# A written-out order from the layers' last steps on, and an image's expert shares spread by two transfers

## The edit

The loops of all engines stop at step 16. What they did from there on, and the loops of the tail, are replaced by a list of calls for each engine. The computations, the buffers and the border between the two phases are as before. Three of the differences:

- Some joint work moves ahead of the border. Before, the layers' phase held the joint stage of image 0 up to the sums of keys and values. Now it also holds image 0's query output, attention and two of its four hidden products, and image 1's key norms and sums.
- In the tail, the parts of the joint stages of images 1, 2 and 3 stand in a new order among the parts of the experts.
- An image's shares are read back in two transfers, for experts 0 and 1 and for experts 2 to 7, with a semaphore for each.

TensorE in the layers' phase:

```diff
-            for s in range(STEPS):
+            for s in range(LEAVES):
-                joint(s, LEAVES + 3, J.sum_over_tokens, 0)
-                joint(s, LEAVES + 2, turn_first_image)
-                joint(s, LEAVES + 1, turn_joint_weights)
-                joint(s, LEAVES + 3, J.with_values, 0)
-                joint(s, LEAVES + 3, J.key_value_sums, 0)
-                joint(s, LEAVES + 2, J.gram_products, 0)
-                joint(s, LEAVES + 1, joint_weight_products)
...
+            scores_for_max(14, 7)
+            scores(13, 7)
+            mlp_down(12)
+            turn_maxima(14)
+            values(13, 1, 0)
+            values(13, 1, 1)
+            project_out(13)
+            scores(14, 0)
+            scores(14, 1)
+            scores_for_max(15, 0)
+            scores_for_max(15, 1)
+            scores(14, 2)
+            scores(14, 3)
+            project_values(15)
+            scores(14, 4)
+            scores_for_max(15, 2)
+            scores(14, 5)
+            values(14, 0, 0)
+            turn_second(13)
+            scores_for_max(15, 3)
+            scores(14, 6)
+            scores(14, 7)
+            scores_for_max(15, 4)
+            mlp_up(13)
+            scores_for_max(15, 5)
+            scores_for_max(15, 6)
+            values(14, 0, 1)
+            scores_for_max(15, 7)
+            mlp_down(13)
+            turn_joint_weights()
+            turn_maxima(15)
+            values(14, 1, 0)
+            values(14, 1, 1)
+            joint_weight_products()
+            scores(15, 0)
+            scores(15, 1)
+            project_out(14)
+            scores(15, 2)
+            scores(15, 3)
+            turn_first_image()
+            scores(15, 4)
+            scores(15, 5)
+            J.gram_products(0)
+            scores(15, 6)
+            scores(15, 7)
+            turn_second(14)
+            values(15, 0, 0)
+            values(15, 0, 1)
+            mlp_up(14)
+            values(15, 1, 0)
+            values(15, 1, 1)
+            J.sum_over_tokens(0)
+            mlp_down(14)
+            J.with_values(0)
+            project_out(15)
+            J.key_value_sums(0)
+            J.turn_rows(1)
+            turn_second(15)
+            J.gram_products(1)
+            mlp_up(15)
+            J.query_output(0)
+            J.attend(0)
+            J.turn_attention(0)
+            mlp_down(15)
+            J.sum_over_tokens(1)
+            J.mlp_up(0, 0)
+            J.mlp_up(0, 1)
```

VectorE in the layers' phase, from step 16 on:

```diff
+            maximum(14, 7)
+            mlp_residual(12)
+            leave_layers(0)
+            J.final_norm(0)
+            softmax_divided(13)
+            attention_residual(13)
+            maximum(15, 0)
+            maximum(15, 1)
+            second_norm(13)
+            values_with_bias(15)
+            for u in range(2, 6):
+                maximum(15, u)
+            maximum(15, 6)
+            maximum(15, 7)
+            mlp_residual(13)
+            J.joint_statistics(0)
+            copy_turned_weights()
+            leave_layers(1)
+            softmax_divided(14)
+            J.joint_norm(0)
+            J.final_norm(1)
+            copy_weight_products()
+            attention_residual(14)
+            second_norm(14)
+            J.square_norms(0)
+            J.joint_statistics(1)
+            J.over_key_norms(0)
+            J.joint_norm(1)
+            softmax_divided(15)
+            mlp_residual(14)
+            J.key_products(0)
+            attention_residual(15)
+            leave_layers(2)
+            second_norm(15)
+            J.final_norm(2)
+            J.square_norms(1)
+            J.over_query_norms(0)
+            J.over_key_norms(1)
+            J.joint_statistics(2)
+            mlp_residual(15)
```

TensorE in the tail, up to image 3's hidden products:

```diff
-            for s in STEPS:
-                stage(s - 4, turn_shares)
-                stage(s - 5, first_layer, 2, 1)
-                stage(s - 2, J.query_output)
-                stage(s - 6, second_layer, 7)
-                stage(s - 5, first_layer, 3, 0)
-                stage(s - 6, turn_back)
...
+            J.with_values(1)
+            J.mlp_up(0, 2)
+            J.mlp_up(0, 3)
+            J.key_value_sums(1)
+            J.mlp_down(0)
+            J.query_output(1)
+            J.turn_rows(2)
+            J.attend(1)
+            J.gram_products(2)
+            J.turn_attention(1)
+            turn_expert_rows(0)
+            J.mlp_up(1, 0)
+            J.mlp_up(1, 1)
+            gates(0)
+            J.mlp_up(1, 2)
+            J.mlp_up(1, 3)
+            J.mlp_down(1)
+            turn_shares(0)
+            J.sum_over_tokens(2)
+            expert_biases(0)
+            J.with_values(2)
+            J.key_value_sums(2)
+            first_layer(0, 0, 0)
+            J.turn_rows(3)
+            first_layer(0, 0, 1)
+            J.query_output(2)
+            turn_expert_rows(1)
+            J.attend(2)
+            J.gram_products(3)
+            J.turn_attention(2)
+            first_layer(0, 1, 0)
+            first_layer(0, 1, 1)
+            J.mlp_up(2, 0)
+            J.mlp_up(2, 1)
+            gates(1)
+            J.mlp_up(2, 2)
+            J.mlp_up(2, 3)
+            first_layer(0, 2, 0)
+            first_layer(0, 2, 1)
+            J.mlp_down(2)
+            J.sum_over_tokens(3)
+            first_layer(0, 3, 0)
+            first_layer(0, 3, 1)
+            J.with_values(3)
+            second_layer(0, 0)
+            first_layer(0, 4, 0)
+            first_layer(0, 4, 1)
+            J.key_value_sums(3)
+            second_layer(0, 1)
+            first_layer(0, 5, 0)
+            first_layer(0, 5, 1)
+            turn_shares(1)
+            J.query_output(3)
+            first_layer(0, 6, 0)
+            first_layer(0, 6, 1)
+            second_layer(0, 2)
+            second_layer(0, 3)
+            first_layer(0, 7, 0)
+            first_layer(0, 7, 1)
+            turn_expert_rows(2)
+            second_layer(0, 4)
+            J.attend(3)
+            gates(2)
+            second_layer(0, 5)
+            second_layer(0, 6)
+            J.turn_attention(3)
+            first_layer(1, 0, 0)
+            first_layer(1, 0, 1)
+            J.mlp_up(3, 0)
+            J.mlp_up(3, 1)
+            first_layer(1, 1, 0)
+            first_layer(1, 1, 1)
+            second_layer(0, 7)
+            J.mlp_up(3, 2)
+            J.mlp_up(3, 3)
...
```

The spread shares and the stores:

```diff
-    spread_in = [ph.sem(f"spread_in{n}") for n in range(NB)]
+    SPREAD_PARTS = ((0, 2), (2, NE))
+    spread_in = [[ph.sem(f"spread_in{k}{n}") for n in range(NB)] for k in range(2)]
-                sp.dma_start(spread[n % 2][:, :, :], weights_dram[n:n + 1].broadcast_to([128, NE, S])).then_inc(spread_in[n], 16)
+                for k, (e0, e1) in enumerate(SPREAD_PARTS):
+                    sp.dma_start(spread[n % 2][:, e0:e1, :], weights_dram[n:n + 1, e0:e1].broadcast_to([128, e1 - e0, S]))\
+                      .then_inc(spread_in[k][n], 16)
-            for s in STEPS:
-                stage(s - 3, spread_shares)
-                stage(s - 7, store)
+            spread_shares(0)
+            spread_shares(1)
+            spread_shares(2)
+            spread_shares(3)
+            store(1)
+            store(0)
+            store(2)
+            store(3)
```

```diff
 def scale_hidden(n, e, f):
     if f == 0:
-        if e == 0:
-            dve.wait_ge(spread_in[n], 16)
+        for k, (e0, _) in enumerate(SPREAD_PARTS):
+            if e == e0:
+                dve.wait_ge(spread_in[k][n], 16)
```

More of the change, by code:

```diff
@@ L656, in _ @@
                     M.turn_weights(pool, s - 2)
-                joint(s, LEAVES + 2, J.one_over_key_norms, 0)
-                joint(s, LEAVES + 2, J.add_last_bias, 1)
-                joint(s, LEAVES + 3, J.one_over_query_norms, 0)
+            pool.wait_ge(C.tail_weights, 16 * TAIL_LOADS)
+            J.final_rstd(0)
+            second_rstd(13)
+            add_mlp_bias(13)
+            J.final_affine(0)
+            J.joint_rstd(0)
+            J.final_rstd(1)
+            second_rstd(14)
+            J.final_affine(1)
+            add_mlp_bias(14)
+            J.one_over_key_norms(0)
+            J.joint_rstd(1)
+            second_rstd(15)
+            J.final_rstd(2)
+            add_mlp_bias(15)
+            J.one_over_query_norms(0)
+            J.final_affine(2)
+            J.one_over_key_norms(1)
+            J.one_over_query_norms(1)
+            J.add_last_bias(0)
+            J.joint_rstd(2)
         @block.vector
@@ L935, in _ @@
                 stage(s - 2, one_over_denominators)
+            for u in range(0, 4):
+                exponential(14, u)
+            exponential(14, 4)
+            exponential(14, 5)
+            second_scaled(13)
+            hidden(13)
+            exponential(14, 6)
+            exponential(14, 7)
+            guard(15)
+            one_over_denominators(14)
+            for u in range(0, 4):
+                exponential(15, u)
+            J.turned_rows(0)
+            exponential(15, 4)
+            exponential(15, 5)
+            exponential(15, 6)
```

(319 more changed lines are left out.)

113 lines of the change are left out of this document (8 added, 105 removed).

## What the kernel has to compute

```python
for i in range(4):                                   # "the layers"
    q, k, v = qkv(layernorm(h, ln1_w[i], ln1_b[i]))  # 8 heads of 16
    h = h + softmax(q @ k.T * scale) @ v @ proj_w[i] + proj_b[i]
    h = h + gelu(layernorm(h, ln2_w[i], ln2_b[i]) @ fc1_w[i] + fc1_b[i]) @ fc2_w[i] + fc2_b[i]
h = concatenate([layernorm(h, norm_w, norm_b), tree_text], axis=1)       # 274 x 128 an image

x = _layernorm(h)                                    # "the joint stage"
q, k, v = l2norm(x @ wq), l2norm(x @ wk), x @ wv     # 128 -> 512
kv = sum(k * v, axis=-2)
attn = (q * kv) @ wo + x
h = h + relu(attn @ w1 + b1) @ w2 + b2 + attn

x = _layernorm(h)                                    # "the experts"
weights = top-2 softmax of (x @ gate_w + gate_b), 0 for the other six
h = h + sum over 8 experts of weights[e] * (relu(x @ w1[e] + b1[e]) @ w2[e] + b2[e])
```

## Where the time went without the edit

| what | value |
|---|---|
| time, median of 3 runs | 402.45 us (400.4 to 404.11) |
| the profiled execution's own time | 405.7 us |
| its span on the slowest core (core 5) | 403.9 us |
| spans of the 8 cores | 394.9 to 403.9 us |
| mean granted TensorE clock of core 5 | 0.935 |
| busy: TensorE | 335.8 us (83%) |
| busy: VectorE | 266.0 us (66%) |
| busy: ScalarE | 207.7 us (51%) |
| busy: GpSimd | 113.2 us (28%) |

### Its profile

One profiled execution on the slowest core, in us unless ns is written; L12 is line 12 of the kernel. 1 busy time (PEld: TensorE's weight loads), 2 busy tenths in 40 slices (PEclk: granted clock), 3 DMA queues, 4 the chain that ended last, 5 costly groups with the idle time before them and its releaser, 6 DMA issues. The chain is left out here.

```text
span 403.9 us, 8514 instructions; the slowest of 8 cores (394.9 to 403.9 us)
## 1 busy us (share of the span) xinstructions
PE 335.8 (83%) x3007; PEld 280.4 (69%) x3007; DVE 266.0 (66%) x937; ACT 207.7 (51%) x429; POOL 113.2 (28%) x215
## 2 busy tenths in 40 slices
PE   0499958988998889888889878936688999998995
PEld 0498945766776767766668666724466879987994
DVE  7334357466777567767677766452238679999994
ACT  1135213577887578877778755614141353534341
POOL 5300021323545244453322332336234122010000
PEclk9999978699999899999999989885699899999999
DMA  3983532243233323212221110000000033030400
GB/s 63 135 140 69 142 100 58 87 125 91 77 104 94 95 66 80 84 42 50 63 63 47 48 32 3 2 0 1 0 2 0 3 111 114 2 112 2 140 16 14
DMA packets 32419, 25.00 MB, mean 62 GB/s; under 512 B 7146, under 2 KB 31059, under 8 KB 31865
## 3 DMA queue, kind: packets, MB, share of 16 engines
q1 hardware_dynamic: 31222, 23.78, 23.1%
q10 hardware_dynamic: 1155, 0.68, 0.7%
HBM read 14.01 MB, written 0.60 MB: 36 GB/s over the span
## 5 line engine op out<-in xcount | busy, mean ns | idle before, releaser
L670 DVE TENSOR_REDUCE att_negm<-bank 99x2 f32<-99x394 f32 x128 | 69.7, 565 | 22.9 <-PE bank L965 20.8
L845 ACT ACTIVATE att_E<-bank 99x396 f32<-99x396 f32 (+1 forms) x128 | 59.2, 504 | 21.8 <-PE bank L950 21.2
L950 PE MATMUL bank<-qst,kst 114*99 114x198 f32 (+1 forms) x256 | 51.8, 301 | 1.2 <-ACT att_E L845 0.8
L965 PE MATMUL bank<-kst,qst 112*99 112x198 f32 x256 | 49.6, 287 | 1.3 <-DVE att_negm L670 0.8
L950 PEld LDWEIGHTS bank<-qst,kst 114*99 114x99 f32 (+1 forms) x256 | 35.7, 181 | 11.7 <-issue 5.0
L965 PEld LDWEIGHTS bank<-kst,qst 112*99 112x99 f32 x256 | 35.0, 173 | 7.6 <-issue 4.1
L582 POOL TENSOR_TENSOR att_ve<-att_mv,eps 99x2 f32<-99x2 f32 x16 | 3.1, 195 | 97.7 <-DVE att_mv L684 97.7
L356 PE MATMUL bank<-emb_w,emb_img 112*98 112x128 f32 x128 | 25.1, 368 | 5.6 <-ACT emb_img L197 5.6
L985 PE MATMUL bank<-att_E,vblk 98*32 98x198 f32 (+1 forms) x512 | 28.8, 343 | 0.9 <-ACT att_E L845 0.9
L985 PE MATMUL bank<-att_E,oblk 98*32 98x198 f32 (+1 forms) x512 | 28.4, 340 | 0.0
L356 PEld LDWEIGHTS bank<-emb_w,emb_img 112*98 112x98 f32 x128 | 23.9, 270 | 5.7 <-issue 5.7
(11 more groups left out here) (220 smaller groups left out, 842.7 us busy)
## 6 DMA issues: line engine op xcount, KB each, us to landing
qst<-att_parts SPq DMA_DIRECT2D x96, 49.5 KB, 2.3
kst<-att_parts SPq DMA_DIRECT2D x96, 49.5 KB, 2.3
tail_spread<-weights_dram SPq DMA_DIRECT2D x4, 1096.0 KB, 5.9
emb_img<-in_x_dram SPq DMA_DIRECT2D x12, 196.0 KB, 10.8
tail_ew<-in_L_ffn_w_dram SPq DMA_DIRECT2D x16, 128.0 KB, 2.4
layers_fc<-in_L_tok_fc_w_dram SPq DMA_DIRECT2D x1, 512.0 KB
layers_fc<-in_L_tok_fc_w_dram SPq DMA_DIRECT2D x2, 256.0 KB
tail_w<-in_L_attn_w_dram SPq DMA_DIRECT2D x2, 256.0 KB
```

Of the source, the lines that this page charges most:

```text
L670: dve.tensor_reduce(negm[p][:, c_, g::PAIRS], src, AX.X, ALU.max, negate=True).then_inc(maxed, 1)
L845: act.activation(E[c_][0:nk, g, :, :], score_bank[u % 2][0:nk, 0:2 * NTP].rearrange("p (j t) -> p j t", j=2), ACT.Exp, scale=HD ** -0.5).t ...
L950: mm = pe.matmul(score_bank[u % 2][0:nk, j * NTP:(j + 1) * NTP], kst[q4][j][0:GUARD + 2, g, c_ * CP:c_ * CP + nk], qst[q4][0:GUARD + 2, g, :],
L965: mm = pe.matmul(max_bank[u % 2][0:CP, j * NTP:(j + 1) * NTP], qst[q4][0:GUARD, g, c_ * CP:(c_ + 1) * CP], kst[q4][j][0:GUARD, g, :], star ...
```

## Expected

TensorE's order and waits from the layers' drain on were taken as the bound; half the idle time (8 us) plus half the clock's loss (3 us) gave 402.5 - 11 = 391.5 us, range 384 to 400 us.

## Timing with the edit

Change in run time: -5.3%.

The changed kernel takes 381.12 us (median of 4 runs, 380.56 to 381.66) against 402.36 us for the kernel before. The ratio is 0.9473, with a 95% interval of 0.9427 to 0.9519: 21.2 us faster. In a few executions, of the kernel before too, the cores of one die are granted a lower clock and take longer (430.52 us, where the same kernel takes 403 to 407 us otherwise); the times and ratios here are those of the other executions. The slowest core of the profiled execution is now core 0, with a span of 378.8 us.

A forecast was written before the change was run, and what follows sets the result against it.

The forecast's parts named there:

- What bounds the stretch: From the layers' drain on, TensorE's order and waits set the time, some 22 us open; experts' stage cannot shorten much.
- Why the waits were there: TensorE waits on single chains with nothing behind: 6.2 us softmax division, 3.0 second norm, 2.5 border; joint work enters them.
- The chain of the last item stays, and its engines now carry more work: In the drain, the last item's softmax, norm, GELU, residual chain stays, with more work between its links; no size given.
- 8 us of idle time and 3 us of clock, together 11: From 260 to 310 us: half of 15.9 us idle TensorE time and half of the 6.6 us clock loss come back.
- The border between the two phases: Border stays: VectorE ends layers with the last residual; TensorE has only about 2 us behind the matmuls feeding it.
- The split of the shares' transfer: First two experts can start sooner, but shares are mostly waited for behind TensorE and VectorE: counted 0.
- The way to the other side: Joint work delays the last item's chain, VectorE, almost full from 340 us, takes the backlog: about 405 us; slower: 0.08.

## Afterwards

### Why the forecast was wrong: the way was right, the size was half

**The main cause.** The kernel got 21.2 us faster (ratio 0.9473, interval 0.9427 to 0.9519), for the greater part because the new order lets the last items of the layers run through; joint work drawn ahead of the border between the two phases gave the rest. With the new order in both phases, but no work drawn across the border between them, the drain (the stretch from the last item's first norm to the border) took 48.8 us by the median of the cores, against 64.3 us before: 15.5 us less with the same 411 matmuls, and that kernel was 15.2 us faster than before (ratio 0.9621). The new tail (all behind the border) gained nothing behind the old layers' loops (ratio 1.0064).

In the old loops, image 0's joint calls stood ahead of the last item's links on VectorE and ScalarE and were themselves waiting for TensorE, on core 0 3.03 us at the squared key norms, 3.96 us at the copy of the key sums, 4.07 us at the key products. Each engine works its list off in order, so the softmax division, the GELU and the last residual waited with them. Putting just those three calls behind the links brought the last residual 5.8 us forward, the border 4.3 us, and made the kernel before faster by 4.4 us (ratio 0.9891).

Taking all of image 0's joint work out of the old drain shortened it by 10.3 us, with 24 matmuls fewer on core 0. The new order holds that work and is still 5.2 us shorter, so at least as much lies in how it orders the last items' own parts and the norms of images 0 to 2. Some 4 us of it come before the last item's softmax: its denominators' reciprocals start 37.1 us after the first norm, against 40.9 us before, and 41.2 us with image 0's joint work taken out. What brings these 4 us was not divided further.

The Trainium skill, in "PSUM — Partial Sum Buffer", section "Engine vs sequencer instructions", calls the queues of ScalarE, VectorE and GpSimdE "strict FIFO". By that rule a call that waits holds up all that stands behind it; the trace agrees, with the division starting 2.8 us after its denominators were ready.

**What bounds the stretch: right.** I took TensorE's waits in the drain for the open time and the experts' stage for full. In the changed kernel TensorE is busy 39.55 of 40 us from 320 to 360 us, and the new tail, with no joint work drawn out of it, took 112.4 us against 111.1.

**Why the waits were there: wrong.** I said that chains ran with nothing behind them and that the change would fill the holes with joint work. In the new order without any added work the drain's idle time on core 0 fell from 18.0 to 7.5 us. The holes were for the most part not a lack of work, but work in the wrong place. The filling exists and is the smaller part: drawing the joint calls ahead of the border cost 3.5 us in the drain, saved 10.8 us in the tail, and gained 6.0 us of time. It needs the tail written for it: the new layers' phase with the tail's old loops gained 14.8 us, no more than the new order without the drawn-ahead work, though part of what is missing there may come of mixing two orders.

**"The chain of the last item stays, and its engines now carry more work": wrong, and this is the step that failed.** I took the last item's chain of softmax, norm, GELU and residual to be as long after the change as before, or longer. Its last residual came 60.4 us after its first norm before, 50.0 us after the change, and 47.6 us in the new order without the added work. With the chain held fixed I gave back half of the idle time and half of the clock; no row of the trace stood behind either half.

**The sum: 8 us of idle time and 3 us of clock, together 11: both terms too small.** On core 0, whose two traces start the drain within 0.2 us of each other, TensorE lost 13.3 us of idle time (29.2 to 15.9 us from the last item's first norm to the end) and 6.1 us of busy time for the same matmuls (151.10 to 145.03 us), as the clock granted in the drain rose from 0.79 to 0.91: 19.4 us together, where I had 11. The sum also started from 50 us only, 260 to 310 us on the slowest core, while the drain begins some 36 us sooner there (at 223.7 us) and the tail had idle time of its own.

**The border between the two phases: it stays, as I said, but cheaper.** TensorE waited 2.5 us there before and 0.8 us after, as ScalarE no longer ends the layers with the scaled output weights of image 0 behind the last residual.

**The split of the shares' transfer: counted as 0, and not seen in the time.** With one transfer for all eight experts the changed kernel took 381.89 us (ratio 0.9487, interval 0.9433 to 0.9541). On four of its cores VectorE then waited for the shares, 0.2 to 2.5 us in all, and with the split on none.

**The way to the other side:** the added joint work delays the last item's chain, VectorE is too full to take the backlog, and the time is about 405 us. Its first half came about in small. On core 0 the matmuls in front of the last GELU ended at 265.2 us, but ScalarE waited 5.05 us at a copy of image 0's query output that the change put ahead of it, and the GELU started at 268.5 us. The last residual came 2.4 us later than without the added work, and the 10.8 us saved in the tail outweighed that. Putting the copy behind the GELU was not tried. The old layers' loops with the new tail took 405.9 us, but not by this way: the last residual came at 60.9 us there, against 60.4 us.

### What to carry to other kernels

When a software pipeline drains while the next stage starts, look at the last item's links one by one: is each ready before it starts, and what stands ahead of it on its engine? Here a call of the next stage that waited for another engine did less harm behind the link; moving three of them was worth 4.4 us, and the changed kernel still has one ahead of its last GELU. Only then ask what could fill the waits, and price both: the shorter chain and the clock that comes back with it.

### What the runs showed of the hardware

The granted clock differed between cores in the same execution. In the changed kernel cores 0 and 1 run the same 448 matmuls in the drain:

```profile
217.90:273.00 55.10, 48.51 (x448) 38.49 (x448) 36.58 (x151) 33.04 (x67) 21.73 (x37) 0.91 0.05 15
220.30:271.30 51.00, 44.19 (x448) 35.02 (x448) 36.97 (x151) 32.81 (x67) 21.72 (x37) 1.00 0.06 16
```

Core 1 kept 2.4 GHz (1.00) and drained in 51.0 us; core 0 was granted 0.91 and needed 55.1 us. The idle time is nearly the same (6.8 and 6.6 us), so the 4.1 us lie in TensorE's busy time, which is 4.3 us longer on core 0. Before the change the fall lasted longer: core 0 was granted 1.00 from 250 to 260 us, 0.64 on the mean of the next ten microseconds, in which TensorE was busy for 3.80 us only, and 0.50, that is 1.2 GHz, from 270 to 283.3 us:

```profile
250.00:260.00 10.00, 8.69 (x100) 5.87 (x98) 3.00 (x13) 7.38 (x14) 3.83 (x7) 1.00 0.01 2
260.00:270.00 10.00, 3.80 (x12) 2.28 (x10) 5.15 (x33) 0.52 (x1) 4.91 (x8) 0.64 0.00 1
270.00:283.30 13.30, 7.25 (x24) 5.29 (x24) 3.11 (x11) 5.03 (x10) 3.88 (x7) 0.50 0.00 0
```

A quarter of a spread transfer, issued just ahead of the other three, did not land in a quarter of the time. The issues of the changed kernel on core 0 (last number: median us to landing) show 274 KB in 5.5 us and 822 KB in 7.2 us; before, 1096 KB took 7.0 us on the same core. What 274 KB would take with nothing behind them was not run.

```profile
tail_spread<-weights_dram SPq DMA_DIRECT2D x4, 822.0 KB, 7.2
tail_spread<-weights_dram SPq DMA_DIRECT2D x4, 274.0 KB, 5.5
```
